# The last sequence of stage one handed on chip to stage two, and the first expert pair moved behind the first step's scores

## The edit

The eight sequences lie in the lists and in memory in another order: the last one of stage one is stored as the first, the others one place further, and the host turns the output back by one. The turned parts xT of stage one are allocated for both stages and are what stage two reads as its first sequence; the first load, turning and split of stage two are gone. The counters are set by SyncE, GpSimd and ScalarE, a third each, and TensorE waits for all three. In the first step, the first pair's rows, gate, up and turn come behind the turned scores, and the second pair's rows, gate and up come behind the first pair's down product; the other engines' orders follow.

```diff
+def turn_of(n):
+
+    return 0 if type(n) is int and n == B - 1 else n + 1
...
-                sp.dma_start(xnv[bass.ds(n, 1)].rearrange("o p t c -> p (o t) c"), xn[:]).then_inc(xn_stored, 16)
+                sp.dma_start(xnv[bass.ds(turn_of(n), 1)].rearrange("o p t c -> p (o t) c"), xn[:])\
+                    .then_inc(xn_stored, 16)
...
@@ stage two, SyncE
-            load_x(0)
-            for s in counts:
+            for s in counts[0::3]:
                 sp.sem_inc(s, START)
+            sp.sem_inc(x_in, 16)
             sp.sem_inc(begun, 1)
...
@@ GpSimd
+            for s in counts[1::3]:
+                pool.sem_inc(s, START)
+            pool.sem_inc(begun, 1)
             nc.gpsimd.memset(pool_zero[:], 0.0).then_inc(pool_const, 1)
...
                     gather(0, 0)
-                    gather(0, 1)
...
-                if not (is_last(i) and g + 2 >= PAIRS):
+                if has_before(i, g) and not (is_last(i) and g + 2 >= PAIRS):
                     gather(i, g + 2)
                 for u in range(UN):
                     causal(i, g, u)
...
+                if not has_before(i, g):
+                    gather(0, 1)
+                    gather(0, 2)
...
@@ ScalarE
                     act.wait_ge(const_set, 2)
-                    expert_rows(0, 0)
-                    expert_tanh(0, 0)
-                    expert_turned(0, 0)
-                if has_after(i, g):
+                if has_before(i, g) and has_after(i, g):
                     expert_rows(i, g + 1)
...
                 exps(i, g, 2)
-
-            x_high(0)
+                if not has_before(i, g):
+                    expert_rows(0, 0)
+                    expert_tanh(0, 0)
+                    expert_turned(0, 0)
+                    expert_rows(0, 1)
+                    expert_tanh(0, 1)
+
+            for s in counts[2::3]:
+                act.sem_inc(s, START)
+            for s in (x_full, xo_hi, xo_lo):
+                act.sem_inc(s, KC)
+            act.sem_inc(begun, 1)
...
@@ VectorE
                     dve.wait_ge(table_in, 32)
                     nc.vector.tensor_copy(row_g[:], table[:, :, 0])
                     nc.vector.tensor_copy(row_s[:], table_s[:, :, 0]).then_inc(table_ready, 1)
+                shift_copy(i, g)
+                if has_after(i, g):
                     rope_products(i, g, 1)
-                    expert_gate(0, 0)
-                    shift_copy(i, g)
-                else:
-                    shift_copy(i, g)
-                    if has_after(i, g):
-                        rope_products(i, g, 1)
...
+                if not has_before(i, g):
+                    expert_gate(0, 0)
+                    expert_out(i, g)
+                    expert_gate(0, 1)
+                else:
+                    if has_after(i, g):
+                        expert_gate(i, g + 1)
+                    expert_out(i, g)
+
-            x_low(0)
...
@@ TensorE
-                if not before:
-                    expert_rows(0, 0)
-                    expert_gate_up(0, 0, 0)
-                    expert_gate_up(0, 0, 1)
-                    expert_turn(0, 0)
                 shifts(i, g)
-                if after:
+                if before and after:
                     expert_rows(i, g + 1)
                 scores_t(i, g, 0)
-                if after:
+                if before and after:
                     expert_gate_up(i, g + 1, 0)
...
                 scores_t(i, g, 2)
+                if not before:
+                    expert_rows(0, 0)
+                    expert_gate_up(0, 0, 0)
+                    expert_gate_up(0, 0, 1)
+                    expert_turn(0, 0)
                 expert_down(i, g)
-
-            pe.wait_ge(begun, 1)
-            turn_x(-1)
+                if not before:
+                    expert_rows(0, 1)
+                    expert_gate_up(0, 1, 0)
+                    expert_gate_up(0, 1, 1)
+
+            pe.wait_ge(begun, 3)
```

More of the change, by code:

```diff
@@ L69, in build @@
         entry = sbw("entry", [P, 2, NT * TOPK, 2])
-        stage_one(nc, d, ident, w_parts, row_u, entry)
-        stage_two(nc, d, ident, w_parts, row_u, entry)
+        xT = [sbw(f"xT_{a}", [P, KC, S], F32R) for a in "hl"]
+        stage_one(nc, d, ident, w_parts, xT, row_u, entry)
+        stage_two(nc, d, ident, w_parts, xT, row_u, entry)
+def turn_of(n):
+    return 0 if type(n) is int and n == B - 1 else n + 1
 def list_entry(nc, d, row_u, entry, u, k):
@@ L78, in list_entry, with stage_one @@
         in_=entry[:, u, k, :], in_offset=None)
-def stage_one(nc, d, ident, w_parts, row_u, entry):
+def stage_one(nc, d, ident, w_parts, xT, row_u, entry):
     with ExitStack() as ctx:
@@ L107, in stage_one @@
         xn = sb("xn", [P, NT, H])
-        xT = [sb(f"xT_{a}", [P, KC, S], F32R) for a in "hl"]
         h = sb("h", [P, 2, S])
@@ L250, in sequence @@
                     sp.wait_ge(y_ready, START + NT * n + t + 1)
-                    sp.dma_start(ov[bass.ds(n, 1), t].rearrange("o p c -> p (o c)"), y_out[:, t % 2])\
+                    sp.dma_start(ov[bass.ds(turn_of(n), 1), t].rearrange("o p c -> p (o c)"), y_out[:, t % 2])\
                         .then_inc(y_stored[t % 2], 16)
@@ L475, in sequence @@
                 finish((2, 3))
-                nc.vector.tensor_scalar(tok[:], tok[:], float(S), None, ALU.add).then_inc(x_free[u], 1)
+                step = S if after != 1 else -S * (B - 1)
+                nc.vector.tensor_scalar(tok[:], tok[:], float(step), None, ALU.add).then_inc(x_free[u], 1)
                 b, full = tp_use(i, u, TP_RANK)
@@ L590, in _, with stage_two @@
             both(sequence, pe)
-def stage_two(nc, d, ident, w_parts, row_u, entry):
+def stage_two(nc, d, ident, w_parts, xo, row_u, entry):
     with ExitStack() as ctx:
@@ L614, in stage_two @@
         ea, eb = bank("ea"), bank("eb")
-        xo = [sb(f"xo_{a}", [P, KC, S], F32R) for a in "hl"]
         oo = [sb(f"oo_{a}", [P, NG, S], F32R) for a in "hl"]
@@ L1213, in step @@
                     x_low(i + 1)
-                if has_after(i, g):
-                    expert_gate(i, g + 1)
-                expert_out(i, g)
-            x_low(0)
+                if not has_before(i, g):
[6 more added lines that the diff above has]
+                    expert_out(i, g)
             for j in range(2):
@@ L1450, in _constants @@
     c["lower"] = (p[:, None] < p[None, :]).astype(np.float32)
-    c["tok0"] = p[:, None] + P * np.arange(NT, dtype=np.float32)[None, :]
+    c["tok0"] = S + p[:, None] + P * np.arange(NT, dtype=np.float32)[None, :]
     c["spill0"] = np.float32(E * CAP) + p[:, None] * (NT * TOPK) + np.arange(NT * TOPK, dtype=np.float32)[None, :]
@@ L1491 @@
     r = _run(nc, [{f"in_{k}": v for k, v in arrays.items()}], core_ids=[0])
-    return r.results[0]["out_rows"][0:T].reshape(B, S, H)
+    return np.roll(r.results[0]["out_rows"][0:T].reshape(B, S, H), -1, axis=0)
```

## What the kernel has to compute

```python
x = hidden_states                      # [8, 512, 512] f32
xn = layernorm(x)
q, k, v = xn @ Wq.T, xn @ Wk.T, xn @ Wv.T          # 16 heads of 32, rotary q and k
attn = softmax(causal(q @ k.T / sqrt(32))) @ v @ Wo.T
# feed-forward over the 4096 tokens, 64 experts, top 4 of a softmax router, 64 places each
g = silu(x_e @ w_gate[e]); u = x_e @ w_up[e]       # x_e: the (at most 64) tokens of expert e
routed = scatter_add(w_tok * ((g * u) @ w_down[e]))
shared = (silu(xn @ w_sh_gate) * (xn @ w_sh_up)) @ w_sh_down
return x + attn + routed + shared
```

## Baseline

| | |
|---|---|
| Median of 3 runs | 1446.94 us (1442.62 to 1459.24) |
| Profiled execution, its own time / its span | 1449.13 us / 1447.5 us |
| Busy share of the span | TensorE 92%, VectorE 55%, ScalarE 45%, GpSimd 31% |
| Mean granted TensorE clock | 0.96 |
| TensorE's last matmul of stage one starts at | 297.94 us |
| SyncE's first load after the counters of stage two, cos, issued at | 306.91 us |
| Granted clock and TensorE busy time, 300 to 310 us | 0.60, 0.46 us |
| The same, 310 to 320 us | 0.55, 8.17 us |
| The same, 340 to 350 us | 0.83, 7.34 us |
| The same, 350 to 360 us | 0.83, 8.00 us |
| List loads, issue to landing | table 3.9 us, table_s 6.4 us |
| GpSimd's last list entry starts at | 326.19 us |

### One profiled run, no edit

One profiled execution on the slowest core, in us unless ns is written; L12 is line 12 of the kernel. 1 busy time (PEld: TensorE's weight loads), 2 busy tenths in 40 slices (PEclk: granted clock), 3 DMA queues, 4 the chain that ended last, 5 costly groups with the idle time before them and its releaser, 6 DMA issues.

```text
span 1447.5 us, 26367 instructions
## 1 busy us (share of the span) xinstructions
PE 1335.6 (92%) x8296; PEld 828.5 (57%) x8296; DVE 799.1 (55%) x2818; ACT 651.9 (45%) x1769; POOL 455.5 (31%) x763
## 2 busy tenths in 40 slices
PE   5989899957999999899989999999999999999985
PEld 4877777744555655465555555655565456555543
DVE  5777777754466446435744554456446544764541
ACT  2212121203465546455644565465446455564562
POOL 0345454551233232213222322233123213222322
PEclk9999999978999999899999999999999999999997
DMA  6232323164476466446645754576357636754622
GB/s 202 88 117 87 118 86 124 52 211 110 147 247 208 142 147 209 151 142 164 189 147 150 199 154 147 154 209 208 121 150 227 202 102 146 249 152 146 171 55 37
DMA packets 142569, 219.60 MB, mean 152 GB/s; under 512 B 21120, under 2 KB 88448, under 8 KB 142416
## 3 DMA queue, kind: packets, MB, share of 16 engines
q1 hardware_dynamic: 125872, 192.29, 39.2%
q0 software_dynamic: 16576, 25.74, 10.8%
HBM read 184.30 MB, written 33.98 MB: 151 GB/s over the span
## 4 chain that ended last, share of the span: by engine, by line
PE 65%; issue 5%; DVE 5%; ACT 2%; DMA 1%; POOL 0%; DVEq 0%; ACTq 0%; POOLq 0%
PE ring L56 15%; PE ring L1332 9%; PE ea L1250 7%; PE ring L1267 6%; PE eb L1250 6%; PE ring L1317 6%; PE ring L1303 5%; PE o_bank L1362 5%; PE ring L1338 1%; DVE shift_t L1154 1%; PE ring L1372 1%; PE ring L1278 1%; ACT wide L1014 1%; DVE by_sin L1113 1%; DVE qk L1116 1%
## 5 line engine op out<-in xcount | busy, mean ns | idle before, releaser
L1014 ACT ACTIVATE wide<-wide,bias 128x128 f32<-128x128 f32 (+2 forms) x384 | 217.2, 572 | 209.6 <-DVE bias L1138 209.6
L861 POOL TENSOR_TENSOR pool_idle<-pool_zero 128x1 f32<-128x1 f32 x288 | 59.5, 207 | 771.5 <-ACT prob L996 301.0
L996 ACT ACTIVATE prob<-ring 128x512 f32<-128x512 f32 (+1 forms) x384 | 171.1, 534 | 107.1 <-PE ring L1338 107.1
L1132 DVE CUSTOM_DVE_ANT_0 wide<-ring,mask 128x128 f32<-128x128 f32 (+2 forms) x384 | 172.9, 508 | 22.6 <-issue 20.8
L1332 PE MATMUL ring<-qk 32*128 32x512 f32 (+3 forms) x1024 | 144.0, 472 | 20.0 <-DVE shift_t L1154 18.0
L76 POOL DMA_INDIRECT slots<-entry,row_u x128 | 134.7, 1053 | 37.3 <-issue 37.2
L1317 PE MATMUL ring<-qk 32*128 32x512 f32 (+3 forms) x1024 | 111.0, 476 | 18.0 <-issue 12.8
L1250 PE MATMUL ea<-wgu,xeT 128*64 128x384 f32 x512 | 115.9, 533 | 0.7 <-ACT xeT L949 0.7
L1332 PEld LDWEIGHTS ring<-qk 32*128 32x128 f32 x1024 | 64.3, 185 | 90.2 <-issue 44.4
L56 PE MATMUL ring<-xo_h,w_h 128*128 128x512 f32 x256 | 109.5, 428 | 4.9 <-DVE by_cos L1105 1.5
L1250 PE MATMUL eb<-wgu,xeT 128*64 128x384 f32 x512 | 110.0, 509 | 0.0
(11 more groups left out here) (171 smaller groups left out, 2680.0 us busy)
## 6 DMA issues: line engine op xcount, KB each, us to landing
wgu<-in_w_gate SPq DMA_DIRECT2D x128, 384.0 KB, 4.7
wgu<-in_w_up SPq DMA_DIRECT2D x128, 384.0 KB, 5.4
wdn<-in_w_down SPq DMA_DIRECT2D x64, 768.0 KB, 6.7
x_in<-in_x SPq DMA_DIRECT2D x8, 1024.0 KB, 5.9
xn_rows<-xn SPq DMA_DIRECT2D x8, 1024.0 KB, 4.3
out_rows<-y_out SPq DMA_DIRECT2D x32, 256.0 KB, 2.0
x_rows<-xn_rows SPq DMA_DIRECT2D x8, 1024.0 KB, 10.6
out_rows<-x_rows POOLq DMA_DIRECT2D x32, 256.0 KB, 4.4
```

Source lines behind the costliest of these rows:

```text
L996: nc.scalar.activation(prob[:, h, KOFF[first]:KOFF[first] + width], bank_of("t", g, u, h)[:, 0:width], ACT.Exp, scale=SCALE)\
L1014: last = nc.scalar.activation(part, part, ACT.Exp, bias=bias[:, PLACE[t], h:h + 1], scale=SCALE, accum_out=total[:, PLACE[t], h:h + 1])
L1132: last = nc.vector.tensor_tensor_reduce(out=kept(u, h)[:, col:col + width], in0=part, in1=mask[:, S - width:S], scale=1.0, scalar=-3e38, o ...
```

## Measured

The kernel now needs 1.2% more time.

The changed kernel took 1467.74 us (median of 4 runs, 1464.63 to 1473.8), the kernel before 1450.79 us in the same comparison (1442.62 to 1459.24): a ratio of 1.012 with a 95% interval of 1.0074 to 1.0166. It is slower, by some 17 us, where 8.5 us less was forecast. The profiled execution took 1466.84 us, with a span of 1465.2 us.

What follows compares the result with a forecast made beforehand. The prediction took TensorE to bound the loops, which the change leaves alone; only the seam gains, the second step starting near 369.5 instead of 377.93: 1446.9 - 8.5 = 1438.4 us, between 1431 and 1447.

Steps and rivals of the forecast that it cites:

- the load of the tokens and their turning leave the path at the seam: At the seam: load of 5.77 us and turning go, counters ready near 305, all up to the shifts 9.8 us earlier.
- VectorE's wait for the lists: Ahead of the shift copy: second list load, issued at 328.72, takes 6.4 us to land; copy near 336.5 instead of 356.23.
- The work from the copy to the second step: After the shift copy: 21.7 us as before, plus 11.2 us of the first pair's work, giving 369.4.
- The gain at the seam: Between the stages: second step starts near 369.5 instead of 377.93, 8.5 us gained.
- The rest follows unchanged: From the start of stage two's second step on: nothing further changes, so the 8.5 us gained stays whole.
- The way to slower that was named: First step of stage two: first two pairs, back to back, wait for weights at half clock, costing some 14 us: 1452 us.

## Afterwards

### Why the prediction was wrong

**The main cause.** The change shortened TensorE's instruction stream ahead of stage two's loop by 33 instructions. With that, the top of the loop came to stand about twelve instructions ahead of the end of one of the 16 KB packets in which instructions arrive. At each of the loop's five returns TensorE ran two of its four score products and then stood for 4.2 to 5.3 us. In the profiles its waits with no visible reason at this line went from 12.8 us in 6 places to 34.2 us in 11, and the instruction queue from 71 packets to 76. The five second stops alone are 24.0 us, and the changed kernel lost 23.2 us on the kernel before over the five returns. Two runs show the cause from both sides: with 33 idle instructions put back, the changed kernel had no such stop, 71 packets, and took 1451.43 us instead of 1467.74; with nothing but idle instructions that displaced its loop to the same place, the kernel before had the stops and took 1471.57 us beside 1453.1. With four instructions put back the stop came two matmul records earlier, as a place in the stream would have it.

**That the load of the tokens and their turning leave the path at the seam, with the counters ready near 305 us: right.** The first projection starts at 302.59 us, 7.0 us after the last matmul of stage one (295.60), where the kernel before needed 314.69 - 297.94 = 16.8 us. The estimate of 305 for the counters was too late; it didn't matter, since the lists set the time further on.

**That VectorE's wait for the lists takes part of it back: right.** The shifts were ready at 328.15 and the lists only at 334.10, a wait of 4.30 us; the copy of the shifts, forecast near 336.5, started at 334.30. The sum forecast for it (issued at 328.72, 1 us later, 6.4 us to land) is 336.1. TensorE was to stand for some 6 us ahead of the copy; it had work until 332.8 and stood for 2.3 us.

**The work from the copy to the second step: right in size.** Forecast were 21.7 + 11.2 us, about 33; measured 368.23 - 334.30 = 33.9.

**The gain at the seam, 8.5 us: right to within 2 us.** The second step starts 377.93 - 368.23 = 9.7 us earlier. Of this, 2.3 us come from stage one, whose last matmul starts at 295.60 instead of 297.94 in this execution. Counted from that matmul, the seam takes 72.6 us instead of 80.0, so it gained 7.4 us of the 8.5 forecast; with the loop back in place it took 73.2 us (297.51 to 370.68), a gain of 6.8. That it comes so near is in part two errors that cancel: the copy was 2.2 us earlier than forecast, and the work behind it 1 us longer.

**"The rest follows unchanged": the step that failed.** Behind the seam the forecast put the change at nothing, since it leaves the loop alone. No instruction of the loop was edited, but its place in the stream was. From the last step ahead of the first return (9.5 us ahead) to the second step of sequence 6 (13.7 us behind) the changed kernel lost 23.2 us in five returns. The waits without a reason grew by 21.4 us. Part of the rest is the clock: from 587.74 to 588.98 us, in the matmuls ahead of a stop, the granted clock was 1.00, in the stop 0.53, and from 593.89 to 600.00 us, right behind it, 0.54, near the lower of its two levels (1.2 GHz), and matmuls came 0.43 us apart; in the kernel before, which came back to the top with a shorter stop, it was 1.00 from 598.67 to 604.70 and they came 0.23 us apart. (Not always: behind its last return, with a stop of 2.70 us, they came 0.43 us apart there too.) Against that, the kernel before has waits for the row maxima behind three of its returns, 3.8 us together, that the stops hide in the changed kernel. In the two profiled executions the sum is 9.5 us ahead, 23.2 lost at the returns, 1.7 won back behind them and 5.7 lost from the last step's first scores to the end, where the granted clock fell to 0.50: 17.7 us behind, the difference of the two spans.

**The way to slower that was named, the first two expert pairs waiting for weights at half clock: wrong.** From 296 to 370 us TensorE has no wait for a transfer of data at all, and from 345 to 368.2 us, where the pairs run, the granted clock was 1.00: their groups of four matmuls follow each other every 0.65 us, from 366.19 to 367.48 for one. It got slower for a reason that wasn't among those considered.

**What stays open.** Whether the change is worth its seam gain once the loop is in place isn't settled: 0.9973 of the kernel before, with an interval from 0.9937 to 1.001, holds both 0.5% and nothing. The profiled execution of that kernel kept its lead, from 7.1 us in the last step ahead of the first return to 9.4 us in the last step of all, and then ended only 4.0 us ahead (a span of 1443.5 us beside 1447.5). How far ahead of a packet's end the top of a loop must stand for the second stop to vanish wasn't tried either; the runs have about eight and twelve instructions ahead of it (stop) and some 21 behind it (none). Nor is it shown what sets the length of the second stop, 3.2 to 5.6 us: in the one looked at (588.98 to 593.89 us) the transfer engines were busy all through with other data, and no run tried it without.

### What to carry to other kernels

Code that runs ahead of a long loop also decides where the loop's top lies in the instruction packets, so a change outside a hot loop can cost or give time in every turn. When steps of an unedited loop get slower, look for a wait put down to "issue" in the middle of one line's records, compare the packets of the instruction queue, and run the kernel once with as many idle instructions added as the change removed, before anything is concluded from its time. Compare the start of the same step in both kernels, step by step: a lead that is constant and then shrinks turn by turn points at the loop's return.

### What the runs showed of the hardware

Coming back to the top of stage two's loop costs TensorE a stop of 0.8 to 2.9 us in all these kernels, even where the place is good. Where the packet's end follows within some twelve instructions, a second stop of 3.2 to 5.6 us comes on top, and a packet more per return.

A short loop has none of this. Stage one's loop comes back to its top at about 89 and 161 us in the kernel before; from 60 to 230 us TensorE executed 672 matmuls and 671 weight loads there, the instruction queue q8 moved no packet, and no wait of TensorE is put down to "issue". Its code, some 600 instructions for a turn, stayed at hand.

Stage two's loop did not. TensorE executes 892 weight loads and 892 matmuls for a turn; at 256 instructions to a packet (the block of the Trainium skill's page Runtime: NRT & Kernel Launch, section "Instruction fetch mechanics") that is an estimate of 7.0 packets, with register instructions and waits on top, and the queue moved 9 in one turn of the kernel before (598.67 to 739.93 us) and 10 in one of the changed kernel (587.74 to 731.37). The same section gives TensorE room for 2,048 instructions; this loop has about 1,900 for a turn, and it was fetched anew all the same. Why isn't shown.

A stop of 4 to 5 us costs more than itself, since the granted clock was 0.54 in the 6.11 us behind one, after 1.00 ahead of it.
